# GNN block on one core: the steps of a slot of the GCN layers summed in one PSUM bank, one add per slot, the edge scale moved to the dense part

## The diff under test

The GCN layers get a function of their own, `conv_slots`; `conv_layer` keeps the SAGE layers, and in `sage2` it no longer evicts and stores S. In `conv_slots` a matmul of zeros (bf16, 128 x 512) clears the bank, the four steps add into it at the quarter of the tile they belong to, counted from the slot's first tile (three more register loads on TensorE, from a second half of `tabs`), and one unscaled add of 128 x 512 takes the bank to the ring. The scale by `dinv` is a VectorE multiply per block ahead of the transposes, or part of the relu of `gcn2` on ScalarE (four instructions in place of one). The prefill reads the layer's T, so `gcn0` stores no S; `gcn1` still stores one, with the bias of the last layer times the root of the degree. The dense stages start one slot later.

```diff
-    for m in range(SUB):                       # add, DVE
-        it.wait(dve, added, SUB, m)
-        here = AG[:, bass.ds(at[m], D)]
-        nc.vector.scalar_tensor_tensor(here, psS[s][:, m*P:(m+1)*P], WS[...], here, ALU.mult, ALU.add)
+    here = AG[:, bass.ds(at, BLK)]
+    nc.vector.tensor_tensor(here, here, psS[s][:, :], ALU.add).then_inc(added, 1)
...
+    nc.tensor.matmul(psS[s][:, :], k["zb"][:, 0:P], k["zb"][:, :], start=True, stop=True)   # work, PE
+    if it.first < OPEN:
+        for _ in range(2):
+            nc.tensor.matmul(psS[s][:, :], k["filler"][:, 0:P], k["zb"][:, :], start=False, ...)
     for m in range(SUB):
-        last = nc.tensor.matmul(psS[s][:, m*P:(m+1)*P], OH[...], G[...], start=True, stop=True)
+        here = psS[s][:, bass.ds(to[m - 1], P)] if m else psS[s][:, 0:P]
+        last = nc.tensor.matmul(here, OH[...], G[...], start=False, stop=True, ...)
...
+    def scale(it):                             # DVE; gcn0 and gcn1
+        nc.vector.tensor_tensor(A[:, s, :, :], ring(it)..., weight[...].broadcast_to([P, SUB, D]), ALU.mult)
...
-    nc.scalar.activation(Z[:, s, :, :]..., ring(it), ACT.Relu)        # ACT; gcn2
+    for m in range(SUB):
+        last = nc.scalar.activation(Z[:, s, m, :], ring_tile(it, m), ACT.Relu, scale=weight[...])
...
-    for m in range(SUB):                       # take, ACT; sage2 and gcn0
-        last = nc.scalar.activation(So[:, s, m, :], psO[s][:, m*P:(m+1)*P], ACT.Copy, scale=k["dinv2"][...])
...
-    conv_layer(nc, k, "sage2", ..., T_out=T[1], S_out=S[1], gT_out=GT, x_in=a["x"], x_out=X1, x_real=True)
-    conv_layer(nc, k, "gcn0", by_dst, "gcn", T[1], S[1], dinv, ..., T_out=T[0], S_out=S[0], ...)
+    conv_layer(nc, k, "sage2", ..., T_out=T[1], gT_out=GT, x_in=a["x"], x_out=X1)
+    conv_slots(nc, k, "gcn0", by_dst, T[1], T[1], dinv, ..., T_out=T[0], ...)
```

More of the change, by code:

```diff
@@ L183, in _ @@
                 nc.vector.memset(k["filler"][:, :], 1.0)
+                nc.vector.memset(k["zb"][:, :], 0.0)
 ZW = SUB * 2 * D
@@ L497, in _ @@
                 nc.vector.tensor_scalar(one[:, :], deg[:, :], 1.0, None, ALU.add).then_inc(made, 1)
+                dve.wait_ge(made, 2)
+                nc.vector.tensor_tensor(k["root"][:, :], k["dinv"][:, :], one[:, :], ALU.mult)
             @block.gpsimd
@@ L523, in plan @@
         Sp = ph.sb("Sp", [GT_, 4])
-        wT = ph.sb("wT", [GT_, 2, 4, P])
+        wT = ph.sb("wT", [GT_, 4, P])
         q = ph.sb("q", [EC, NC])
@@ L536, in plan @@
         psF = [ph.ps(f"psF{x}", [P, 512]) for x in range(2)]
-        psW = [ph.ps(f"psW{x}", [P, 512]) for x in range(2)]
+        psW = ph.ps("psW", [P, 512])
         ps = [ph.ps(f"ps{x}", [P, 512]) for x in range(4)]
@@ L558, in _ @@
                 first = k["first"]
-                ch = Chain(dve, chain, 24)
+                ch = Chain(dve, chain, 26)
                 ch.start(0)
@@ L585, in _ @@
                 dve.wait_ge(wturned, 1)
-                for x in range(2):
-                    nc.vector.tensor_copy(wT[:, x, :, :],
-                                          psW[x][0:GT_, :].rearrange("p (g c) -> p g c", g=4))
+                nc.vector.tensor_copy(wT[:, :, :], psW[0:GT_, :].rearrange("p (g c) -> p g c", g=4))
                 for h in range(2):
@@ L616, in _ @@
                 ch.link(nc.vector.tensor_tensor(wrap[:, :], wrap[:, :], bt[:, :], ALU.add))
-                ch.link(nc.vector.tensor_scalar(tabs[0:1, :], wrap[0:1, :], float(D), None, ALU.mult))
+                ch.link(nc.vector.tensor_scalar(tabs[0:1, 0:NT], wrap[0:1, :], float(D), None, ALU.mult))
+                slots = lambda ap: ap.rearrange("p (s k) -> p s k", k=SUB)
+                ch.link(nc.vector.tensor_tensor(
+                    slots(wrap[:, :]), slots(bt[:, :]),
+                    slots(bt[:, :])[:, :, 0:1].broadcast_to([P, SLOTS, SUB]), ALU.subtract))
+                ch.link(nc.vector.tensor_scalar(tabs[32:33, NT:2 * NT], wrap[32:33, :], float(D), None, ALU.mult))
                 ch.link(nc.vector.tensor_copy(cti[:, :], ct[:, :]))
-                ch.link(nc.vector.tensor_scalar(tabs[32:33, :], cti[32:33, :], RG - 1, 7, ALU.bitwise_and,
+                ch.link(nc.vector.tensor_scalar(tabs[32:33, 0:NT], cti[32:33, :], RG - 1, 7, ALU.bitwise_and,
                                                 ALU.logical_shift_left))
@@ L636, in _ @@
                                                    ALU.mult, ALU.add)
-                    for x, ws in enumerate(("WS_inv", "WS_dinv")):
-                        bank = (ps[2 + h], psW[h])[x]
-                        last = nc.vector.tensor_copy(k[ws][:, cols], bank[:, 0:HT])
+                    last = nc.vector.tensor_copy(k["WS_inv"][:, cols], ps[2 + h][:, 0:HT])
                 ch.link(last)
@@ L645, in _ @@
                 ident = k["ident"]
[L646 to L649, removed]
+                for g in range(4):
+                    nc.tensor.transpose(psW[0:GT_, g * P:(g + 1) * P], k["inv"][:, g * GT_:(g + 1) * GT_],
+                                        ident[:, :])
                 pe.wait_ge(chain, 6)
@@ L671, in _ @@
                 last.then_inc(stepped, 1)
-                pe.wait_ge(chain, 22)
+                pe.wait_ge(chain, 24)
                 for h in range(2):
@@ L678, in _ @@
                                          stop=x == 1)
[L679 to L683, removed]
+                    for g in range(4):
+                        last = nc.tensor.matmul(ps[2 + h][:, 0:HT], wT[:, g, :], ind[:, g, cols], start=g == 0,
+                                                stop=g == 3)
                 last.then_inc(picked, 1)
@@ L1226, in halves, with conv_layer @@
     return psO[2 * it.mod(2) + h][:, :].rearrange("p (m w d) -> p m w d", m=2, w=2)
[L1229 to L1236, removed]
+def conv_layer(nc, k, name, by_dst, T_in, S_in, WS, w_next, bias=None, row_bias=None, T_out=None, S_out=None,
+               gT_out=None, x_in=None, x_out=None, makes=False):
+    ends = x_in is not None
     RX = 8
-    inner = sage and not ends
+    inner = not ends
     with Phase(nc, name) as ph:
@@ L1245, in conv_layer @@
         hot, arrived, done, added, passed = (ph.sem(x) for x in ("hot", "arrived", "done", "added", "passed"))
-        turned, evac, lrelud, mult, out, outS, resid = (
-            ph.sem(x) for x in ("turned", "evac", "lrelud", "mult", "out", "outS", "resid"))
-        lg, st, ss, lx, sx, sg, sh = (
+        turned, evac, lrelud, mult, out, outS = (
+            ph.sem(x) for x in ("turned", "evac", "lrelud", "mult", "out", "outS"))
+        st, ss, lx, sx, sg = (
             [ph.sem(f"{x}{u}") for u in range(n)]
[L1250 to L1260, removed]
+            for x, n in (("st", 2), ("ss", 2), ("lx", 8), ("sx", 8), ("sg", 2)))
+        psT = [ph.ps(f"psT{u}", [P, BLK]) for u in range(2)]
+        psO = [ph.ps(f"psO{u}", [P, BLK]) for u in range(4 if inner else 2)]
+        hT = ph.sb("hT", [P, 2, BLK])
+        To = tile(ph, "To", 2)
+        if inner:
+            So = tile(ph, "So", 2)
+            hx = ph.sb("hx", [P, 2, BLK])
         if ends:
@@ L1321, in load_x @@
                     it.wait(sp, normed, 1, 1 - RX)
[L1322 to L1326, removed]
+                    load_rows(sp, X[:, it.mod(RX), :, :], x_in, it, lx[it.mod(RX)], real=True)
                 def store_x(it):
@@ L1342, in store_next @@
                     store_rows(sp, T_out, To[:, it.mod(2), :, :], it, st[it.mod(2)])
-                    it.wait(sp, outS, 1, 1)
-                    store_rows(sp, S_out, So[:, it.mod(2), :, :], it, ss[it.mod(2)])
+                    if inner:
+                        it.wait(sp, outS, 1, 1)
+                        store_rows(sp, S_out, So[:, it.mod(2), :, :], it, ss[it.mod(2)])
                 stages = [(2, SLOTS, store_hot)] if makes else [(0, SLOTS, load_hot)]
                 stages += [(0, NB, prefill)]
-                if proj:
-                    stages += [(OPEN, NB, load_g)]
                 if ends:
                     stages += [(OPEN, NB, load_x), (OPEN + 6, NB, store_x)]
-                if h_out is not None:
-                    stages += [(OPEN + 8, NB, store_h)]
                 if gT_out is not None:
                     stages += [(OPEN + 8, NB, store_g)]
-                if nxt:
-                    stages += [(OPEN + (10 if ends else 7), NB, store_next)]
+                stages += [(OPEN + (10 if ends else 7), NB, store_next)]
                 sweep(sp, stages, cuts=[RB, OPEN + NB - 1], unroll=8 if ends else 4)
@@ L1364, in _ @@
                 for u in range(2):
-                    if h_out is not None:
-                        sp.wait_ge(sh[u], 16 * (NB // 2))
                     if gT_out is not None:
                         sp.wait_ge(sg[u], 16 * (NB // 2))
-                    if nxt:
-                        sp.wait_ge(st[u], 16 * (NB // 2))
+                    sp.wait_ge(st[u], 16 * (NB // 2))
+                    if inner:
```

(132 more changed lines are left out.)

273 lines of the change are left out of this document (265 added, 8 removed).

## The program it belongs to

```python
deg = segment_sum(ones, dst) + 1            # self loop included
dinv = rsqrt(deg);  norm = dinv[src] * dinv[dst]
residual = x @ Wr + br
h = relu(gcn(x, W0, b0)) + residual         # gcn(h): z = h @ W
h = relu(gcn(h, W1, b1))                    #   segment_sum(z[src] * norm, dst)
h = relu(gcn(h, W2, b2))                    #   + z * dinv**2 + b
x = x + h                                   # then layernorm and relu
```

## Where the time went without the edit

| stretch | part | PE (matmuls) | DVE | ACT | clock | DMA |
|---|---|---|---|---|---|---|
| 3200 to 3300 | `sage2`, dense | 62.95 (366) | 65.13 | 71.32 | 0.86 | 0.91 |
| 4000 to 4100 | `gcn0`, dense | 78.61 (475) | 46.48 | 60.13 | 0.95 | 0.78 |
| 4300 to 4400 | `gcn1`, head | 71.30 (468) | 58.54 | 1.18 | 1.00 | 0.85 |
| 4500 to 4600 | `gcn1`, dense | 67.69 (446) | 56.46 | 37.88 | 0.90 | 0.77 |
| 5000 to 5100 | `gcn2`, dense | 41.90 (163) | 68.55 | 47.88 | 0.50 | 0.87 |

### One profiled run, no edit

The page is one execution under the profiler, slowest core; times in us unless marked ns, Lnnn a source line. Parts: engine busy times, 40 slices in busy tenths (PEclk is TensorE's granted clock), DMA queues, the critical chain, the costliest instruction groups (busy, mean ns, idle before and its releaser), DMA issues. The chain is left out here.

```text
span 8342.7 us, 156040 instructions
## 1 busy us (share of the span) xinstructions
PE 6052.1 (73%) x31118; PEld 4244.5 (51%) x31118; DVE 5153.5 (62%) x17967; ACT 3088.5 (37%) x7990; POOL 3653.6 (44%) x3849
## 2 busy tenths in 40 slices
PE   5769967397888866657776764399999872223998
PEld 1324413175767755545555643388888542222554
DVE  5968759487767666645445666644444335555898
ACT  0522204161432327744523414422222430001887
POOL 0643306545343242223233242245555017776999
PEclk9989959799999998889999975599999985555999
DMA  5033320087879788868877788656666892222554
GB/s 202 1 110 124 119 83 1 4 296 252 284 258 296 232 268 299 268 231 289 261 242 249 241 273 266 224 172 190 191 191 189 278 307 59 59 60 77 160 165 138
DMA packets 878383, 1587.15 MB, mean 190 GB/s; under 512 B 127287, under 2 KB 233682, under 8 KB 877032
## 3 DMA queue, kind: packets, MB, share of 16 engines
q1 hardware_dynamic: 615190, 1161.14, 41.5%
q0 software_dynamic: 109888, 241.89, 11.1%
q10 hardware_dynamic: 152978, 180.04, 6.0%
HBM read 890.73 MB, written 694.61 MB: 190 GB/s over the span
## 5 line engine op out<-in xcount | busy, mean ns | idle before, releaser
L1290 POOL DMA_INDIRECT gcn_G<-T,by_dstother x588 | 560.5, 953 | 1198.5 <-PE gcn_psS L1392 798.0
L1290 POOL DMA_INDIRECT sage_G<-T,by_dstother x588 | 585.5, 996 | 1064.0 <-PE sage_psS L1392 778.2
L1459 DVE SCALAR_TENSOR_TENSOR gcn_AG<-gcn_psS,WS_dinv,gcn_AG 128x128 f32 x1764 | 618.8, 351 | 474.9 <-DVE gcn_AG L1459 249.6
L1459 DVE SCALAR_TENSOR_TENSOR sage_AG<-sage_psS,WS_inv,sage_AG 128x128 f32 x1764 | 618.5, 351 | 467.6 <-DVE sage_AG L1459 221.9
L1392 PE MATMUL gcn_psS<-gcn_G,gcn_OH 128*128 x3528 | 597.7, 323 | 379.6 <-DVE gcn_AG L1459 335.6
L1392 PEld LDWEIGHTS gcn_psS<-gcn_G,gcn_OH 128*128 128x128 f32 x3528 | 534.3, 227 | 464.3 <-issue 442.6
L885 PE MATMUL e_psS<-e_msg,e_same 128*128 128x136 f32 x392 | 156.3, 502 | 585.2 <-issue 430.2
L1748 ACT ACTIVATE mlp_HT<-mlp_psH,m_b 128x512 f32<-128x512 f32 x392 | 269.6, 688 | 771.9 <-PE mlp_psH L1697 771.9
L1392 PEld LDWEIGHTS sage_psS<-sage_G,sage_OH 128*128 128x128 f32 x3528 | 463.1, 196 | 133.9 <-issue 103.6
L1392 PE MATMUL sage_psS<-sage_G,sage_OH 128*128 x3528 | 491.2, 283 | 33.6 <-POOLq L1283 16.7
L1697 PEld LDWEIGHTS mlp_psH<-ident,mlp_R 128*128 128x128 f32 x3136 | 412.4, 192 | 187.9 <-issue 187.9
(11 more groups left out here) (371 smaller groups left out, 15462.6 us busy)
## 6 DMA issues: line engine op xcount, KB each, us to landing
gcn_OH<-OH SPq DMA_DIRECT2D x441, 256.0 KB
sage_AG<-S SPq DMA_DIRECT2D x294, 256.0 KB
T<-sage_To SPq DMA_DIRECT2D x294, 256.0 KB
S<-sage_So SPq DMA_DIRECT2D x294, 256.0 KB
sage_OH<-OH SPq DMA_DIRECT2D x294, 256.0 KB
gcn_AG<-S SPq DMA_DIRECT2D x294, 256.0 KB
PRE<-pre_rows SPq DMA_DIRECT2D x49, 1024.0 KB
T<-gcn_To SPq DMA_DIRECT2D x196, 256.0 KB
```

The costliest lines, as they stand in the source:

```text
L1290: pool.indirect_dma_start(out=G[:, c % RG * D:(c % RG + 1) * D], out_offset=None, in_=T_in[:, :], in_offset=bass.IndirectOffsetOnAxis(ap=b ...
L1459: nc.vector.scalar_tensor_tensor(here, psS[s][:, m * P:(m + 1) * P], WS[:, bass.ds(it.lin(SUB, m), 1)], here, ALU.mult, ALU.add)\
```

## A guess before measuring

The prediction took four layers as bound differently: ScalarE's loop with TensorE in sage2, VectorE in gcn2, partly a store loop in dense gcn0 and gcn1. Sum: 45 + 75 + 10 - 10 = 120 us less, 8215 us, range 8115 to 8310.

## On the chip

Faster: a run takes 1.7% less time than it did.

The changed kernel takes 8199.6 us (median of 4, 8191.72 to 8210.57) against 8337.43 us (median of 4) before: ratio 0.9834, 95% interval 0.9819 to 0.9849. The profiled execution took 8210.57 us with a span of 8208.3 us, 134.4 us less than the 8342.7 us before.

A forecast was written before the change was run, and what follows sets the result against it.

The forecast's parts named there:

- The dense part of `gcn0`: Dense slots of about 4.6 us: losing the S eviction and shorter adds help, TensorE's added work offsets; 5 us gained.
- the heads: Three heads of 51 slots: TensorE's fillers, matmuls and gap remain, DMA is 0.85 busy; 10 us lost together.
- `gcn2`: Dense slots paced by VectorE at about 5.2 us fall to near 4.4, held by ScalarE's relus and DMA: 75 us gained.
- sage2: Dense slots: ScalarE loses its 1.16 us S eviction, VectorE's 5.76 us order takes over; 0.47 us a slot, 45 us gained.
- the loop through the stores: Said to set part of the dense slot time in gcn0 and gcn1, loosened by the lost S eviction and shorter adds.
- TensorE's floor: Dense gcn0 and gcn1: TensorE gains a 0.27 us clear and three register loads behind a gap of 0.48 us.
- The case in which the prediction would have ended slower: TensorE's added loads near 1 us, exposed over 345 slots in heads, gcn0 and gcn1: about 8560 us; slower chance 0.09.
- gcn1: Dense slots of about 4.5 us: losing the S eviction and shorter adds help, TensorE's added work offsets; 5 us gained.

## Afterwards

### Why the total was right and three of its terms were not

The prediction was 8215 us, range 8115 to 8310, faster with a chance of 0.87; the kernel took 8199.6 us against 8337.43. That the total lies so near is luck. The dense part of `gcn0` gave some 80 us more than its term and code outside the four layers 31.5 us that no term had; the heads cost some 69 us more and `gcn2` gave 34 us less.

**The main cause.** The gain comes from one part of the change, that `sage2` and `gcn0` no longer evict and store the table S. With only this part made on the kernel before, and the four scaled adds a slot kept (one factor of a node's own term is left out there), the kernel took 8199.51 us against 8345.12 beside it (ratio 0.9823), which the whole change did not better (0.9834): `sage2` fell from 771.5 to 716.0 us and `gcn0` from 584.5 to 492.8. The part after which the change is named, sums in one PSUM bank and one add a slot, cost more in these layers than it gave: 79 us in the heads, against 44 in the dense part of `gcn2` and 8 in that of `gcn1`. The totals are equal because the changed kernel is also some 26 us shorter outside the four layers, most of it for a reason that stays open. The cost was the one register load of TensorE that places the steps in the bank: the kernel took 8050 us with this load taken out, and 8128 us, 71 below the change, with the same places loaded four at a time.

**sage2: mechanism right, the store left out.** The prediction said that ScalarE's order loses its 1.16 us eviction and that VectorE's order of 5.76 us takes over, 0.47 us a slot and 45 us in all. (Its own numbers, 6.3 less 5.76, give 0.54.) The dense slot went from 6.07 and 6.21 us to 5.67 and 5.72, 43 us in all; 9 more lie between the last add and the next layer, and the layer gave 51.7 us. ScalarE's waits for VectorE's statistics rose from 0.2 to 33.9 us in 400. With the 256 KB store a block put back but not the eviction, 15 us returned and 36 stayed: by subtraction the eviction was most of it, the store a part that the prediction had left out.

**gcn0: wrong.** The prediction gave its dense part 5 us, on the ground that TensorE would gain a clear and three register loads a slot. The dense slot fell from 4.49 and 4.50 us to 3.72 and 3.50, some 86 us over 97 slots, and by the same 86 us with S dropped and the four adds kept. Two things failed. The first is the loop through the stores, which the prediction names and then discounts. By the waits in the code it runs so: hT, the input of the projection, made by VectorE, lets SyncE issue the next load and, behind it, the stores; their landing frees the buffer of To, the evicted block of T; ScalarE evicts To and, before the change, So; TensorE multiplies into the bank that this frees; and two slots later hT follows. Taking out So's 1.16 us and one store shortened it; with the store put back, 45 us came back, and the other 41 go to the eviction by subtraction. The Trainium skill ("DMA: Bandwidth & Descriptors", "Latency and other measured facts") says that the round trip to the target memory for the receipt of a write is the largest part of a DMA's fixed cost, and that HBM is the slowest target. No run here splits a store's time so. What the trace of the changed kernel shows is that ScalarE stands before To for the landing of a store of T 78 times in the 84 slots from 3780 to 4090 us, 148.9 us in 310, while SyncE's queue waits 121.2 us for hT from 3790 to 4100:

```profile
ACT gcn_To L1896 <- DMA T<-gcn_To: 148.9, 78, 3.9
```
```profile
SPq L1656 <- DVE gcn_hT L1795: 121.2, 82, 3.0
```

The second is that TensorE's floor was put too high, by adding the clear and the loads to gaps that were not its own. The window before had TensorE busy 78.61 us in 21.6 slots, 3.6 us of each slot of 4.6, which left it a whole microsecond. In the changed kernel it is busy 91.77 us of 100 at some 26 slots (601 records, 23 a slot), 3.5 us a slot with the clear in it; only now is it near the bound. The loads cost next to nothing there: with the load of the places taken out the dense slots took 3.59 and 3.58 us, 2 us less over the whole part.

**The heads: direction right, size wrong.** The prediction took 10 us for three heads; they cost 79 us (2.35 to 2.39 us a slot became 2.91). Its reason, fillers, matmuls, a gap and DMA, missed that TensorE's sequencer works its register loads off one after another and that nothing covers them where a slot holds little else: 0.505, 0.772 and 0.482 us of a slot. With the load of the three places taken out the heads ran at 2.02 us and the kernel took 8050 us; with four values loaded in place of three the heads ran at 2.47 us. The 2.02 us lie below the 2.37 before, with the same two other loads and the same number of matmuls in a slot, so that the single add with its one register load did take a wait away. The case in which the prediction would have ended slower, loads near 1 us a slot exposed in the heads, `gcn0` and `gcn1`, was the right mechanism, with 0.8 us, but it acted only in the heads and in the second half of `gcn1`.

**gcn1: close to no gain, as said, but from two halves that cancel.** The prediction gave its dense part 5 us from a slot of 4.5 us. That slot was read in the first half alone; before the change the halves took 4.28 and 3.54 us. The first fell to 4.02, 12 us in all, and the second rose to 3.76, 11 us in all. With the load of the places taken out the second half took 3.37 us, less than before the change: what it lost, it lost to that load. The dense part took 377.5 us against 379.0; the layer lost 27 us, nearly all in the head. It still stores S.

**gcn2: right in one half, and started from the wrong slot.** The prediction gave 75 us, from 5.2 us a slot to 4.4, with VectorE setting the pace. The slots before took 4.75 and 4.89 us: the pair of adds 5.41 us apart, from which it read, was a long one, and its own window (163 matmul records, 8 a slot) gives 4.9. After the change they took 4.74 and 4.05, 4.4 on the mean as forecast, but that is luck, as only one half moved. In the second half VectorE's four adds of 0.35 us, some 1.8 us with their gaps, became one of 0.69, and the slot fell by 0.84 us, 41 us in all; with S dropped and the four adds kept it stayed at 4.92, so this gain belongs to the single add and what goes with it. In the first half, where the ring is still prefilled, the shorter adds moved nothing, so another limit holds the slot at the same length. ScalarE's layernorm waits there for the store of its own result two blocks back, 83.4 us over 40 waits in 220 us, against 5.2 us over 7 waits in 190 us of the second half. With another store of 256 KB a block left out of this layer, and the wait for its landing with it, the first half fell to 4.28 us. In the first half SyncE's queue also stands before the prefill load until VectorE has added, and the stores stand behind it (4850 to 5050 us):

```profile
SPq L1120 <- DVE gcn_AG L1775: 82.6, 37, 3.9
```

So the transfers hold it for the most part; whether through their landing time, the share of the DMA engines or this order in SyncE's queue was not told apart.

**Not forecast and open.** Code that the change does not touch became shorter: the second sort by 8 us and `sage0` by 9. These stand in every kernel built from the changed one and not in the one built from the kernel before; no run says why. `plan`, which builds a scale table less, takes 36.2 us and not 41.0, and that is the change's own.

### What to carry to other kernels

Before an engine's busy share is taken for the bound of a stage, the loop from a store's landing through the buffer it frees, the eviction, and back to the store's place in the issuing queue should be added up: an eviction and a store off such a loop gave 86 us here, where one add of 0.69 us in place of four of 0.35 gave 41. Registers that an engine loads per step are work in its sequencer and have to be summed like busy time: look at them by source line, and try more than one shape of the load, as four values took less than half as long as three here. A slot's length should be the mean of a whole stretch, both halves of it, before a gain is taken off it.

### What the runs showed of the hardware that was not expected

- A load of three consecutive values into TensorE's registers took 0.772 us, one of four from one place earlier 0.336 to 0.340 us, and the four-value load ahead of it 0.505 us. Count and starting place changed together, so which of the two matters is open, and so is why the two loads of four values differ.
- The wait that the profile names before TensorE's clear (1.20 us, put down to VectorE's add) was the sequencer's loads. The idle time before the clear's weight load fell from 1.38 to 0.91 to 0.97 us with the shorter load and to 0.47 to 0.62 without it, though the add stayed as it was; without it the clear at 4150.24 us starts while the add of the slot before, from 4150.18 to 4150.87, still runs.
